# Maxima as two extra contraction rows of the shifted scores

**Trace summary.** One profiled execution on the slowest core, in us unless ns is written; L12 is line 12 of the kernel. 1 busy time (PEld: TensorE's weight loads), 2 busy tenths in 40 slices (PEclk: granted clock), 3 DMA queues, 4 the chain that ended last, 5 costly groups with the idle time before them and its releaser, 6 DMA issues.

```text
span 698.9 us, 17725 instructions
## 1 busy us (share of the span) xinstructions
PE 588.6 (84%) x5541; PEld 476.1 (68%) x5541; DVE 477.1 (68%) x1520; ACT 388.7 (56%) x838; POOL 433.0 (62%) x573
## 2 busy tenths in 40 slices
PE   4999962999998388769999999999951699999991
PEld 2565632998898256446666766766741699999991
DVE  3665551776677467756778779878845477888876
ACT  3444411665565078766677777777640355555550
POOL 2577760576677666544455977887777055666663
PEclk9999995999999579977999999999975699999996
DMA  7999997777777518562973443433113798888858
GB/s 224 241 201 287 284 269 152 211 196 204 209 225 232 185 50 245 209 191 62 262 190 84 119 127 93 142 112 93 40 39 116 227 288 251 251 249 249 250 187 266
DMA packets 106297, 131.21 MB, mean 188 GB/s; under 512 B 16272, under 2 KB 83888, under 8 KB 106096
## 3 DMA queue, kind: packets, MB, share of 16 engines
q1 hardware_dynamic: 92864, 109.40, 57.2%
q0 software_dynamic: 9088, 18.76, 8.2%
q10 hardware_dynamic: 4272, 2.14, 1.0%
HBM read 80.75 MB, written 49.50 MB: 186 GB/s over the span
## 4 chain that ended last, share of the span: by engine, by line
PE 30%; POOL 11%; issue 9%; DVE 2%; DMA 1%; ACT 1%; SPq 1%; DVEq 0%; POOLq 0%
PE psO L2054 10%; PE psA L939 8%; POOL late_rows L358 7%; PE ps L1884 3%; PE ps L1894 2%; PE ps L1896 2%; PE psAO L1914 2%; PE psAO L1923 1%; POOL vb L1690 1%; PE psT L889 1%; POOL X L1480 1%; POOL rstd L1473 1%; DMA kp<-qk_parts 1%; DVE X L2092 1%; SPq L1129 1%
## 5 line engine op out<-in xcount | busy, mean ns | idle before, releaser
L948 POOL DMA_INDIRECT expert_rows<-fo,to x78 | 84.0, 1077 | 63.3 <-DVE fo L2065 49.9
L1735 DVE TENSOR_REDUCE mneg<-ps 128x4 f32<-128x512 f32 x128 | 86.2, 676 | 41.1 <-PE ps L1884 39.6
L948 POOL DMA_INDIRECT expert_rows<-eo,to x78 | 75.1, 963 | 52.4 <-ACT eo L1094 32.3
L1833 ACT ACTIVATE arena<-ps 128x512 f32<-128x512 f32 x128 | 75.5, 590 | 49.4 <-PE ps L1896 48.5
L358 POOL DMA_INDIRECT dispatch_rows<-row,index x64 | 62.4, 976 | 35.3 <-issue 19.2
L921 DVE CAST xh<-psT 128x256 fp32r<-128x256 f32 x78 | 33.1, 424 | 66.0 <-PE psT L889 65.6
L358 POOL DMA_INDIRECT late_rows<-row,index x64 | 63.9, 998 | 20.2 <-issue 15.1
L939 PE MATMUL psA<-xh,wh 128*128 128x256 f32 (+1 forms) x234 | 73.8, 316 | 1.2 <-DVE xl L925 1.0
L1826 ACT ACTIVATE km<-kp,const 96x512 fp32r<-96x512 f32 x96 | 67.7, 712 | 3.3 <-DMA kp<-qk_parts 1.3
L939 PE MATMUL psA<-xh,wl 128*128 128x256 f32 (+1 forms) x234 | 67.4, 288 | 0.0
L939 PE MATMUL psA<-xl,wh 128*128 128x256 f32 (+1 forms) x234 | 67.3, 288 | 0.0
(11 more groups left out here) (227 smaller groups left out, 1567.9 us busy)
## 6 DMA issues: line engine op xcount, KB each, us to landing
late_rows<-tail SPq DMA_DIRECT2D x17, 1040.0 KB, 19.3
wb<-in_W1b SPq DMA_DIRECT2D x29, 578.0 KB
w<-in_W SPq DMA_DIRECT2D x29, 304.0 KB
qk_parts<-qk SPq DMA_DIRECT2D x8, 1024.0 KB, 4.6
qp<-qk_parts SPq DMA_DIRECT2D x48, 128.0 KB, 2.7
kp<-qk_parts SPq DMA_DIRECT2D x48, 128.0 KB, 4.1
qm<-qk_parts SPq DMA_DIRECT2D x192, 32.0 KB
arena<-in_W1b SPq DMA_DIRECT2D x10, 578.0 KB
```

The source lines that it names most:

```text
L948: pool.indirect_dma_start(out=m.ybuf, out_offset=bass.IndirectOffsetOnAxis(ap=to[b][:, a:a + 1], axis=0), in_=out[b][:, a, :], in_offset=N ...
L1735: nc.vector.tensor_reduce(mneg[s % 2][:, g, :], ps1[:, g % 2, :].rearrange("p (j k) -> p j k", j=4), AX_X, ALU.max, negate=True).then_inc( ...
L1833: nc.scalar.activation(prob[s % 2][:, g, :], ps2[:, g % 2, :], ACT.Exp, scale=ATT_SCALE).then_inc(exped, 1)
```

**Old kernel.**

| what | us |
|---|---|
| median of 3 runs | 705.52 |
| lowest and highest | 702.67 to 706.12 |
| the profiled execution | 700.73 |
| its span | 698.9 |
| TensorE busy | 588.6 |
| VectorE busy | 477.1 |
| ScalarE busy | 388.7 |
| GpSimd busy | 433.0 |

**Task.**

```python
H = 16; DK = D // H                      # D = 128
h = _layernorm(x, ln1_g, ln1_b)
q, k, v = jnp.split(h @ w_qkv + b_qkv, 3, axis=-1)
scores = jnp.einsum('bqhd,bkhd->bhqk', q, k) / np.sqrt(DK)
attn = jax.nn.softmax(scores, axis=-1)
o = jnp.einsum('bhqk,bkhd->bqhd', attn, v).reshape(B, S, D)
x = x + o @ w_o + b_o
```

**Modification.** The two parts of the maxima become rows 96 and 97 of the masked queries' tile qm, and rows 96 and 97 of the keys' tile kp hold ones, so one product of 98 rows gives the shifted scores. VectorE copies the turned bank to mxT in one plain copy of 32 by 128, and SyncE brings its two halves of 16 rows to the two rows of qm by one transfer each (`send_max`), which TensorE awaits. The columns of the split maxima are ordered anew for this. VectorE's copy stands earlier in its lap, and SyncE's program interleaves the new transfers with its loads. The selector and its constants go.

```diff
+def send_max(m, sp, s, rows, ready, shifted):
+    sp.wait_ge(ready, s + 1)
+    if s >= 4:
+        sp.wait_ge(shifted, HG * (s - 3))
+    to, half = m.qm[(s // 2) % 2], slice((s % 2) * P, (s % 2 + 1) * P)
+    for w in range(2):
+        sp.dma_start(to[MAX_ROW + w:MAX_ROW + w + 1, :, :, half].rearrange("o g j k -> o (g j) k").bitcast(F32),
+                     rows[HEADS * w:HEADS * (w + 1)].bitcast(F32)).then_inc(m.max_in[s % 2], 16)
+
+def max_landed(engine, m, s):
+    engine.wait_ge(m.max_in[s % 2], 32 * (s // 2 + 1))
...
             def _(sp):
-                for k in range(PAIRS):
+                sp.wait_ge(m.qk_out[1], 16)
+                load_pair(m, sp, 2, 2)
+                send_max(m, sp, 0, mxT[0], mxT_done, shifted)
+                for k in range(1, PAIRS):
                     ahead = k + 1
-                    if 2 <= ahead < PAIRS:
-                        if ahead >= PAIR_BUFFERS:
-                            sp.wait_ge(shifted, HG * 2 * (ahead - PAIR_BUFFERS + 1))
+                    if PAIR_BUFFERS <= ahead < PAIRS:
+                        sp.wait_ge(shifted, HG * 2 * (ahead - PAIR_BUFFERS + 1))
                         if ahead % 2 == 0:
                             sp.wait_ge(m.qk_out[ahead // 2 % 2], 16 * (ahead // 4 + 1))
                         load_pair(m, sp, ahead, ahead % PAIR_BUFFERS)
+                    send_max(m, sp, 2 * k - 1, mxT[1], mxT_done, shifted)
                     if k >= 2:
                         sp.wait_ge(shifted, HG * 2 * (k - 1))
                         load_masked(m, sp, k)
+                    send_max(m, sp, 2 * k, mxT[0], mxT_done, shifted)
                     if k in (2, 3):
                         fill_region(m, sp, EARLY_FILLS + k - 2)
+                send_max(m, sp, SEQS - 1, mxT[1], mxT_done, shifted)
...
                 def spread_max(s):
                     dve.wait_ge(turned, s + 1)
-                    wait(dve, shifted, HG * (s - 1))
-                    nc.vector.tensor_tensor(mxT[s % 2][0:32], bc(psM[0:32, 0:P].unsqueeze(1), 32, 4, P),
-                                            bc(m.const[0:32, C_MASK:C_MASK + 4].unsqueeze(2), 32, 4, P),
-                                            ALU.mult).then_inc(mxT_done, 1)
+                    if s >= 2:
+                        max_landed(dve, m, s - 2)
+                    nc.vector.tensor_copy(mxT[s % 2][:], psM[0:32, 0:P]).then_inc(mxT_done, 1)
...
                     if inner:
                         divide(s - 2)
+                    if routing is None and s + 1 < SEQS:
+                        spread_max(s + 1)
                     if routing is not None:
                         choose_best(r, dve, routing)
                     if s + 2 < SEQS:
                         maximum(s + 2, 2)
                     if varying is not None:
                         post_variance(post, dve, varying)
+                    if routing is not None and s + 1 < SEQS:
+                        spread_max(s + 1)
...
-                    if s + 1 < SEQS:
-                        spread_max(s + 1)
                     if s + 2 < SEQS:
                         maximum(s + 2, 3)
...
                             pe.wait_ge(qm_in[(s // 2) % 2], 16 * 12 * (s // 4 + 1))
-                        pe.wait_ge(mxT_done, s + 1)
+                        max_landed(pe, m, s)
                     wait(pe, exped, HG * s + g - 1)
                     nc.tensor.matmul(ps2[:, g % 2, :].rearrange("p (j k) -> p j k", j=4), kp[side(s)][:, g, tok(s)],
-                                     qm[(s // 2) % 2][:, g, :, tok(s)], start=True, stop=False)
-                    nc.tensor.matmul(ps2[:, g % 2, :], selr[:, g, :], mxT[s % 2][:].rearrange("p j k -> p (j k)"), start=False, stop=True
-                                     ).then_inc(shifted, 1)
+                                     qm[(s // 2) % 2][:, g, :, tok(s)], start=True, stop=True).then_inc(shifted, 1)
```

More of the change, by code:

```diff
@@ L46 @@
 C_ONESB = C_TRI + P
-C_SEL = C_ONESB + P
-C_MASK = C_SEL + 4
+C_MASK = C_ONESB + P
 C_EXP = C_MASK + 4
@@ L71, in constants @@
         c[:, C_ONESB + 32 * j:C_ONESB + 32 * j + 32] = (col // 8 == j)[None, :]
-        c[:, C_SEL + j] = (p < 32) & (p % 8 // 2 == j)
         c[:, C_MASK + j] = (p % 32) // 8 == j
@@ L1121 @@
 PAIR_BUFFERS = 3
+MAX_ROW = 96
 PAIR_LOADS = 16 * 6
@@ L1231, in _ @@
                 for b in range(2):
-                    nc.gpsimd.memset(m.qm[b][:].bitcast(F32), 0.0).then_inc(m.zeroed, 1)
+                    nc.gpsimd.memset(m.qm[b][0:MAX_ROW].bitcast(F32), 0.0).then_inc(m.zeroed, 1)
                 pool.wait_ge(cleared, 2)
@@ L1576, in attention_loads @@
 def attention_loads(m, ctx):
-    m.qp, m.kp = ([m.sb(f"{x}{b}", [96, HG, PAIR], F32R, ctx) for b in range(PAIR_BUFFERS)]
-                  for x in ("qp", "kp"))
+    m.qp = [m.sb(f"qp{b}", [96, HG, PAIR], F32R, ctx) for b in range(PAIR_BUFFERS)]
+    m.kp = [m.sb(f"kp{b}", [MAX_ROW + 2, HG, PAIR], F32R, ctx) for b in range(PAIR_BUFFERS)]
     m.pair_in = m.sems(*(f"a_pair{b}" for b in range(PAIR_BUFFERS)))
-    m.qm = [m.sb(f"qm{b}", [96, HG, 4, PAIR], F32R, ctx) for b in range(2)]
+    m.qm = [m.sb(f"qm{b}", [MAX_ROW + 2, HG, 4, PAIR], F32R, ctx) for b in range(2)]
     m.qm_in = m.sems("a_qm_in0", "a_qm_in1")
+    m.max_in = m.sems("a_max_in0", "a_max_in1")
     m.qk_out = m.sems("p_qk_out0", "p_qk_out1")
@@ L1610, in attention @@
         two = lambda n, s, dt=F32: [m.sb(f"{n}{b}", s, dt, ctx) for b in range(2)]
-        selr = sb("selr", [P, HG, P], F32R)
         qp, kp, pair_in = m.qp, m.kp, m.pair_in
@@ L1616, in attention @@
         mneg = two("mneg", [P, HG, 4])
-        xm = two("xmx", [P, 4, HG, 2])
-        mxT = two("mxT", [P, 4, P], F32R)
+        xm = two("xmx", [P, 2, HG, 4])
+        mxT = two("mxT", [32, P], F32R)
         prob = [m.arena[:, b * HG * 4 * P:(b + 1) * HG * 4 * P].rearrange("p (g k) -> p g k", g=HG) for b in range(2)]
@@ L1624, in attention @@
         psO = m.ps("psAO", [P, 2, 512], ctx)
-        (cleared, made, km_pool, km_act, vb_done, scored, maxed, link, parted, turned, mxT_done, shifted,
+        cleared = m.zeroed
+        (made, km_pool, km_act, vb_done, scored, maxed, parted, turned, mxT_done, shifted,
          exped, mixed, divided, projected, kept) = m.sems(
-            "a_cleared", "a_made", "a_km_pool", "a_km_act", "a_vb", "a_scored", "a_maxed", "a_link", "a_parted",
+            "a_made", "a_km_pool", "a_km_act", "a_vb", "a_scored", "a_maxed", "a_parted",
             "a_turned", "a_mxT", "a_shifted", "a_exped", "a_mixed", "a_divided", "a_projected", "a_kept")
@@ L1669, in mask_k @@
                     for j in range(KM_POOL):
-                        ins = nc.gpsimd.tensor_scalar(km[s % 2][:, :, j, :], kp[side(s)][:, :, tok(s)].bitcast(F32),
+                        ins = nc.gpsimd.tensor_scalar(km[s % 2][:, :, j, :], kp[side(s)][0:96, :, tok(s)].bitcast(F32),
                                                       mask(j), None, ALU.mult)
@@ L1677, in part_max @@
                     wait(pool, turned, s - 1)
[L1678 to L1681, removed]
+                    hi, lo = (xm[p][:, w] for w in range(2))
+                    mine = mneg[p][:]
+                    nc.gpsimd.tensor_copy(hi.bitcast(F32R), mine).then_inc(parted, 1)
+                    pool.wait_ge(parted, 2 * s + 1)
                     nc.gpsimd.tensor_tensor(lo, mine, hi, ALU.subtract).then_inc(parted, 1)
@@ L1694, in _ @@
                 mask_k(1)
-                for b in range(2):
-                    ins = nc.gpsimd.memset(mxT[b][:].rearrange("p j k -> p (j k)").bitcast(F32), 0.0)
-                ins.then_inc(cleared, 1)
                 part_max(0)
@@ L1732, in maximum @@
                     if g == 0:
-                        wait(dve, parted, s - 1)
+                        wait(dve, parted, 2 * (s - 1))
                     dve.wait_ge(scored, HG * s + g + 1)
@@ L1749, in divide @@
                 def divide(s):
-                    dve.wait_ge(made, s + 1)
+                    dve.wait_ge(made, s + 2)
                     wait(dve, projected, s - 1)
@@ L1756, in keep @@
                     nc.vector.tensor_tensor(m.X3[:, s, :], psW[:, 0:P], m.X3[:, s, :], ALU.add).then_inc(kept, 1)
-                for g in range(HG):
-                    ins = nc.vector.tensor_copy(selr[:, g, :], bc(m.const[:, C_SEL + g:C_SEL + g + 1], P, P))
-                ins.then_inc(cleared, 1)
+                for b in range(PAIR_BUFFERS):
+                    ins = nc.vector.memset(kp[b][MAX_ROW:MAX_ROW + 2].bitcast(F32), 1.0)
+                ins.then_inc(made, 1)
                 for g in range(HG):
@@ L1764, in _ @@
                     if g == 2:
-                        dve.wait_ge(cleared, 2)
                         spread_max(0)
@@ L1825, in mask_k @@
                         wait(act, scored, HG * (s - 1))
-                    nc.scalar.activation(km[s % 2][:, :, j, :], kp[side(s)][:, :, tok(s)].bitcast(F32), ACT.Copy,
```

(15 more changed lines are left out.)

**Predicted.** TensorE was taken as the engine nearest its limit in attention, with the added transfers on a loop through the laps. The sum was 705.5 - 5 (removed product) + 15 (fills) = 715.5 us; predicted 715, range 695 to 730.

**Outcome.** The edit cost 3.6% of the run time.

The changed kernel takes 727.76 us (median of 10 runs, 725.63 to 734.41) against 703.39 us before (median of 10 runs). The ratio is 1.0356, with a 95% interval of 1.0328 to 1.0385: slower by 24.4 us.

A forecast was written before the change was run, and what follows sets the result against it.

The forecast's parts named there:

- The removed product is worth about 0.23 us of TensorE each: Attention laps: 128 second products are some 29 us of TensorE, but removal gives back 0.1 to 0.2 us a lap.
- The fills cost 15 us: Early laps: small transfers land behind two region fills, each holding TensorE 6 to 10 us more, about 15 us.
- The loop takes 5.5 to 5.9 us: Attention laps: shifted product to next turn, VectorE's copy, two SyncE issues and landing; some 5 us saved in all.
- The lap to compare with: Attention before the change: the one lap shown, 456.09 - 450.18 = 5.91 us, set against the loop's 5.5 to 5.9.
- How quick a transfer can be: Landing of a new transfer in the attention loop: taken as 1.8 us, the smallest load in the profile.
- The transfers delay SyncE's other loads a little: SyncE's one queue: twelve masked loads and six pair loads are issued a little later; no separate size given.
- The strongest other way I named: Attention: transfers overtake or share with the fills, land under 2 us; lap shrinks 0.5 us, about 691 us; faster: 0.27.

The follow-up runs named there:

- the control: The kernel before with both region fills issued in the stage before the attention, where SyncE's queue is idle: 695.19 us, ratio 0.9981.

**Why the prediction was right or wrong.**

The cause of the measured outcome: the change replaced a product that cost little by a DMA that the next lap awaits. The laps of the attention grew from 191.6 to 217.9 us, in two parts. About half is the two region fills, the large background writes that SyncE issues in two early laps: issued in an idle stretch of the stage before instead, they let the changed kernel's ratio fall from 1.036 to 1.017, and the three laps in which they run from 33.9 to 18.6 us, while the same move left the kernel before at 0.998. The other half stands in all the other laps: when each transfer brought the maxima of the sequence before and so had one more lap to land, with all traffic kept, the whole kernel took 704.97 us, ratio 1.005, and the 23 late laps 136.8 instead of 153.4 us. What was left above the kernel before lay in the fills' laps (27.8 against 17.2 us).

Point by point:

- **Direction and size.** I forecast slower, 715 us or 9.5 above the 705.5 I started from. The kernel took 727.76 us, within the range of 695 to 730, but the change is 24.4 us, two and a half times as large.
- **The removed product is worth about 0.23 us of TensorE each, and only some 5 us to the kernel if the rest holds.** Without any transfer the kernel took 694.84 us against 701.50: 6.7 us. The value was about right; that it would be had with the transfers in place was not.
- **The fills cost 15 us.** The three laps grew by 33.9 - 17.2 = 16.7 us. The size was right, the mechanism only for the smaller part. I had the transfers queue behind a fill that takes 19.3 us to land. With the fills issued by ScalarE's queue the three laps still took 29.2 us, and four of SyncE's six pair loads still 1.2 to 1.4 us each to issue; only with the fills' bytes gone from the stretch did they fall. So at most some 4.7 us were the fills' place in SyncE's queue, and most of the rest is their bytes beside the loads and the transfer, whichever engine issues them. SyncE's order has a part in it still, as the pair loads slowed by the fill stand ahead of the transfer; with the transfer put ahead of them nothing was run. The Trainium skill, "DMA: Bandwidth & Descriptors", section "Issuing engines are not separate DMA queues", says that DMAs issued by ScalarE, SyncE or GpSimd run on the same 16 DMA engines and interleave. By that page a fill moved to another queue keeps delaying the others, and these runs agree (29.2 against 33.9 us).
- **The loop takes 5.5 to 5.9 us, so the laps give 5 us back. This is the step that failed.** In place of -5 us stood +9.6 (1.9 in the first five laps, 7.7 in the late ones, what the lower clock cost there included). The mean late lap took 6.67 us. Already the sum was off: its terms, 2.5 us from the first shifted product to the end of the next turn, 0.3 to 0.6 for VectorE's copy, 0.7 to 0.8 for two issues and 1.8 for the landing, make 5.3 to 5.7 us and not 5.5 to 5.9. Two terms were too small. From the end of the turn to the end of the copy passed 0.3 to 1.2 us in the late laps, and 1.1 us or more in ten of the 23, against 0.3 to 0.6. And from the start of the issues to a product that waited for them passed 2.47 to 2.52 us in five late laps, just the 2.5 to 2.6 forecast, but 3.0 to 3.9 us in seven others. The two issues alone took 1.14 us, about 0.57 us each and not the 0.40 of a masked load. In the five laps whose transfer was as quick as forecast the copy took 1.1 to 1.2 us and the lap still 6.3 to 6.6 us, so the landing alone is not what undid the gain.
- **The lap to compare with.** I set the loop against one lap of 5.91 us. The late laps before repeat 5.9, 7.2, 5.2 and 7.0 us, a mean of 6.33. In the kernel whose transfers had a lap more, the late laps took a mean of 5.95 us; with the loop in them those of the changed kernel took 6.67.
- **How quick a transfer can be.** In an early lap with no load issued just before it, a transfer took 1.87 us from the end of its first issue, near my 1.8. The Trainium skill, "DMA: Bandwidth & Descriptors", section "Anatomy of one DMA — SWDGE (gpsimd) path", puts a fixed cost of about 2.0 us on a DMA issued by GpSimd. These were issued by SyncE, and 1.87 us is close to that figure; seven of the late laps took longer. Which of the other loads lengthens them is not shown.
- **The transfers delay SyncE's other loads a little.** This was not little. The kernel before with the transfers and SyncE's new order added, but awaited by no product, took 713.21 us, ratio 1.017. GpSimd waited 12.0 us for key loads instead of 5.7, ScalarE 7.9 instead of 1.3, and TensorE's products 3.0 us for masked queries instead of none and 6.2 us for ScalarE instead of 0.6.
- **The clock** was in no step. It was granted at a mean of 0.76 in the stretch from 348 to 362 us, where before it was 1.00, and a later fall made four laps 28.7 us instead of 25.9. The waits are not its only cause. From 380 to 500 us the mean was 0.95 in the changed kernel and 0.97 with no transfer at all, but 1.00 in the kernel before and also in the kernel before with unawaited transfers, whose TensorE waited for loads. So the late falls go with the second product's removal; how far the waits deepen them is not shown.
- **The first maximum** was in no step either: VectorE's writing of the ones takes three times 0.91 us before it, and turn 0 comes some 0.8 us later after the start of the attention.

The strongest other way I named, a lap shorter by half a microsecond, did come about in part in the kernel whose transfers had a lap more: its late laps shrank by 8.9 us in 23, about 0.4 us each, against the kernel before. It was the slack that was missing.

What stays open: how the loss outside the fills divides between the landing itself, the wait for VectorE's copy and the loads that SyncE holds back while it waits for the maxima. Giving the transfers another lap relieves all three. It was not tried to issue the transfers from a queue of their own with the loads left in the old order, nor to put VectorE's copy earlier.

**What to carry to other kernels.**

A transfer in place of an instruction must be priced as a loop and not as bytes: add up producer, wait, issue, landing and consumer, and compare with the lap that the engines would otherwise run; if it doesn't fit, give it a stage more of lookahead, or leave the instruction. A wait put into the middle of an in-order loading program also delays every load behind it, so look at what that queue does next. And large background writes that cost nothing while all loads run laps ahead (the control moved by 0.2%) cost some 13 us once a small transfer is on the path; another issuing queue cures little of that (4.7 of 16.7 us in the laps concerned, and the whole kernel's ratio of 1.031 is not clear of 1.036), another stretch of time does.

**What the runs showed of the hardware.**

- In the changed kernel two transfers of 16 rows of 512 bytes into one partition took 1.14 us of SyncE's queue, 8 KB each, while twelve masked loads of 32 KB took 4.27 us in one late lap: the small ones were the dearer to issue, 0.57 against 0.36 us.
- With a fill of two times 1,040 KB under way, the issue of most pair loads of 128 KB rose from about 0.5 us to 1.2 to 1.4 us, whether SyncE or ScalarE had issued the fill. Six pair loads took 7.4 us to issue instead of 2.9, and the small transfer behind them took 4.91 us to land instead of 1.87.
- From 380 to 500 us TensorE's granted clock had a mean of 1.00 in the three kernels with two products a group (the one before, the same with the fills moved, the same with unawaited transfers) and of 0.94 to 0.97 in the five with one. The kernel without any transfer is among the five, at 0.97. In the changed kernel the fall (440 to 465 us, mean 0.80) lay in the middle of otherwise regular laps.
